# Sixteen units of the first FFN product inside the last attention period, a reordered first phase, and ternary weights by way of int32

**Profile.** One profiled execution on the slowest core, in us unless ns is written; L12 is line 12 of the kernel. 1 busy time (PEld: TensorE's weight loads), 2 busy tenths in 40 slices (PEclk: granted clock), 3 DMA queues, 4 the chain that ended last, 5 costly groups with the idle time before them and its releaser, 6 DMA issues.

```text
span 2315.7 us, 35817 instructions; the slowest of 8 cores (2308.4 to 2315.7 us)
## 1 busy us (share of the span) xinstructions
PE 1912.3 (83%) x11984; PEld 1062.6 (46%) x11984; DVE 1602.7 (69%) x2247; ACT 1068.5 (46%) x1621; POOL 367.8 (16%) x544
## 2 busy tenths in 40 slices
PE   0111586999999999998589899999898979999997
PEld 0111353667575675756344444444344434444443
DVE  3567653775766766655749999999977556868682
ACT  3878135666666665656644444444378500000000
POOL 0000001000000001010111111111121241515150
PEclk9755697999999999998689999999999989999998
DMA  9998476677677777666845555666699785757561
GB/s 311 335 328 280 129 259 235 228 252 243 222 240 243 241 244 241 221 220 233 294 142 185 177 189 185 193 203 200 200 295 318 251 294 192 233 173 235 178 232 45
DMA packets 90020, 527.84 MB, mean 228 GB/s; under 512 B 12528, under 2 KB 12784, under 8 KB 38640
## 3 DMA queue, kind: packets, MB, share of 16 engines
q1 hardware_dynamic: 38448, 264.42, 34.4%
q0 software_dynamic: 46784, 244.35, 31.6%
q10 hardware_dynamic: 4608, 16.78, 2.6%
HBM read 475.17 MB, written 50.33 MB: 227 GB/s over the span
## 4 chain that ended last, share of the span: by engine, by line
PE 51%; DVE 17%; DMA 15%; issue 10%; ACT 5%; DVEq 1%; POOL 0%; SPq 0%; ACTq 0%; POOLq 0%
PE bk L1262 17%; PE ac L1105 8%; PE ac L1092 8%; PE ac L1098 5%; DMA ss<-w 4%; PE bk L1220 3%; DMA ss<-wa 3%; DVE wr L510 3%; DVE wr L513 3%; DMA hq_d<-qb 3%; PE tp L1138 2%; PE op L1151 2%; PE sp L1125 2%; DMA ws<-wa 2%; DVE zz L721 2%
## 5 line engine op out<-in xcount | busy, mean ns | idle before, releaser
L1220 PE MATMUL bk<-wr,xf 128*128 128x512 bf16 x2048 | 453.0, 384 | 20.1 <-DVE wr L513 18.8
L1262 PE MATMUL bk<-w2q,hqT 128*128 128x512 bf16 x2048 | 451.8, 382 | 20.6 <-DVE w2q L513 13.7
L862 ACT ACTIVATE ss<-ss 128x2048 f32<-128x2048 f32 x162 | 309.1, 1908 | 127.7 <-DMA ss<-w 86.5
L1262 PEld LDWEIGHTS bk<-w2q,hqT 128*128 128x128 bf16 x2048 | 201.3, 98 | 270.8 <-issue 36.2
L1220 PEld LDWEIGHTS bk<-wr,xf 128*128 128x128 bf16 x2048 | 201.4, 99 | 267.8 <-issue 34.8
L936 ACT ACTIVATE pr<-sp,nb,qs 128x2048 bf16<-128x2048 f32 (+7 forms) x128 | 167.8, 1311 | 199.0 <-DVE nb L689 198.3
L686 DVE TENSOR_REDUCE mx<-sp 128x1 f32<-128x2048 f32 (+7 forms) x128 | 173.7, 1357 | 100.4 <-PE sp L1126 99.7
L1105 PE MATMUL ac<-wq,xqT 128*128 128x256 bf16 x2048 | 234.6, 275 | 9.9 <-ACT vv L915 6.5
L1092 PE MATMUL ac<-xqT,wq 128*128 128x512 bf16 x1024 | 234.1, 385 | 6.3 <-DVE wq L513 6.0
L513 DVE SCALAR_TENSOR_TENSOR wr<-ws,wsc,wr 128x1024 bf16<-128x1024 f32 x160 | 205.5, 1285 | 16.7
L1105 PEld LDWEIGHTS ac<-wq,xqT 128*128 128x128 bf16 x2048 | 200.1, 99 | 34.9 <-issue 10.9
(11 more groups left out here) (142 smaller groups left out, 2399.4 us busy)
## 6 DMA issues: line engine op xcount, KB each, us to landing
ss<-w POOLq DMA_DIRECT2D x128, 1024.0 KB, 7.0
ws<-w SPq DMA_DIRECT2D x128, 1024.0 KB, 5.9
ws<-wa SPq DMA_DIRECT2D x78, 1024.0 KB, 10.5
ss<-wa SPq DMA_DIRECT2D x18, 1024.0 KB, 17.0
xs<-x_all POOLq DMA_DIRECT2D x16, 1024.0 KB, 17.9
ss<-wp POOLq DMA_DIRECT2D x16, 1024.0 KB, 6.7
h_d<-hr POOLq DMA_DIRECT2D x128, 128.0 KB, 2.4
ws<-wp SPq DMA_DIRECT2D x16, 1024.0 KB, 6.9
```

Source lines behind the costliest of these rows:

```text
L862: a.activation(buf[:, :], buf[:, :], AF.Abs, accum_out=cs[:, n:n + 1]).then_inc(a_sum.sem, a_sum.up(n))
L1220: m = te.matmul(bk[u % 6][:, :], xf[t][:, cc * P:(cc + 1) * P], wr[f % 2][:, cc * 512:(cc + 1) * 512], start=(cc == 0), stop=(cc == CC - 1))
L1262: m = te.matmul(bk[t][:, :], hqT[q][t][:, (fc % 16) * P:(fc % 16 + 1) * P], w2q[n % 4][:, e * 512:(e + 1) * 512], start=(fc == 0), stop=(f ...
```

**Starting point.**

- median of 3 runs: 2326.2 us (2321.08 to 2327.79)
- profiled execution: 2317.22 us, its span 2315.7 us
- busy share of TensorE, VectorE, ScalarE: 83%, 69%, 46%
- one unit of 16 matmuls of 512 columns, in the chain of waits: 3.45 us
- first product of group 0 starts: 272.94 us
- last attention period: about 1077 to 1173 us
- first FFN product: 1173 to about 1659 us
- second FFN product: about 1885 to the end

**Task.**

```python
xn = layernorm(x)                                   # x: (4, 2048, 2048) float32
# attention: every weight w becomes clip(round(w / mean|w|), -1, 1) * mean|w|  (ternary),
# every activation row becomes clip(round(v * 127 / max|v|), -128, 127) * max|v| / 127
q, k, v = split(bitlinear(xn, w_qkv))               # 16 heads of 128
o = softmax(causal(q @ k.T / sqrt(128))) @ v
attn = bitlinear(o, w_proj)
# FFN: each bitlinear layer-norms its input, quantizes it in the same way, adds a bias
h = gelu(bitlinear(layernorm(xn), w1) + b1)         # 2048 -> 8192, exact gelu
ffn = bitlinear(layernorm(h), w2) + b2              # 8192 -> 2048
out = x + attn + ffn
```

**Patch.** Units 0 to 15 of the first FFN product are issued in slots 2 to 15 of the last attention period, into the two PSUM banks that the q, k and v units used; VectorE's part of each follows in its slot, and ScalarE's Gelu and square come two units at a time. The buffers of the ternary weights move, four of their pieces are made ternary a period earlier and the last 16 sums of pieces move out of the last period into the seven before it. In the first phase the reading of weights starts after four tiles of x, four sums stand in a step where six stood (the other 16 after the steps), and the row of scales bck is made step by step. A weight is made ternary by multiplying with the reciprocal of its scale, a minimum with 1, a conversion to int32 in place, and a maximum with -1 into bf16, where two comparisons stood. The projection's inputs are quantized two blocks later (f = 3 to 10). Cut to its core:

```diff
+def early(s):
+    return range(16 * (s - 2) // 14, 16 * (s - 1) // 14) if s >= 2 else range(0)
+def early_gelu(s):
+    return range(early(s).start // 2 * 2 - 2, early(s).start // 2 * 2) if (
+        s >= 3 and early(s).start // 2 > early(s - 1).start // 2) else range(0)
...
+    wi = [at(f"wi{i}", 2048, I32, 152 + 8 * i) for i in range(3)]
-    wr = [at(f"wr{i}", CC * 512, BF16, 32 + 16 * i) for i in range(2)]
+    wr = [at(f"wr{i}", CC * 512, BF16, (128, 48)[i]) for i in range(2)]
-    rmx = at("rmx", NT * 512, BF16, 128)
-    rmn = at("rmn", NT * 512, BF16, 136)
+    rmx = at("rmx", NT * 512, BF16, 32)
+    rmn = at("rmn", NT * 512, BF16, 40)
-    w2q = [at(f"w2q{i}", 2048, BF16, 32 + 4 * i) for i in range(4)]
+    w2q = [at(f"w2q{i}", 2048, BF16, 128 + 4 * i) for i in range(4)]
...
 # SyncE
             for n in range(NA):
+                if n == 0:
+                    s.wait_ge(ld_x.sem(3), ld_x.full(3))
...
-            for n in range(NA, NA + 3):
+            for n in range(NA, NA + 7):
                 load_piece(n)
...
 # VectorE: tern_half
-                v.tensor_scalar(dst, src, wsc[:, 4 + col:5 + col], None,
-                                ALU.is_lt).then_inc(v_tern.sem, v_tern.up())
+                near = wi[n % 3][:, lo:hi]
+                v.tensor_scalar(near, ws[n % 3][:, lo:hi], wsc[:, 4 + col:5 + col], 1.0, ALU.mult,
+                                ALU.min).then_inc(v_tern.sem, v_tern.up())
                 v.wait_ge(v_tern.sem, v_tern.n)
-                v.scalar_tensor_tensor(dst, src, wsc[:, 8 + col:9 + col], dst,
-                                       ALU.is_gt, ALU.subtract).then_inc(v_tern.sem, v_tern.up((n, h)))
+                v.tensor_scalar(piece_dst(n, lo, hi), near, -1.0, None,
+                                ALU.max).then_inc(v_tern.sem, v_tern.up((n, h)))
...
 # VectorE: first phase
             for k in range(NP + 2):
                 if k >= 2:
                     x_quant(k - 2)
+                if 1 <= k <= NP:
+                    x_scale(k - 1)
+                    v.wait_ge(v_small.sem, v_small.at(("xsc", k - 1)))
+                    bck_diag(k - 1)
                 if k < NP:
                     x_stats(k)
-                if 1 <= k <= NP:
-                    x_scale(k - 1)
                 if k >= 2:
                     x_evac(k - 2)
+                    bck_evac(k - 2)
-            for q in range(4):
-                if q >= 1:
-                    v.wait_ge(p_bc.sem, p_bc.at(q - 1))
-                for i in range(4):
...
 # VectorE: attention
+                    if sg == 112:
+                        wscale_sum(2, NA + N1, NA + N1 + NPJ)
+                        wscale_sum(3, NA + N1 + NPJ, 192)
+                        wscale_fin(2, ac[0][:, 0:1], float(C * C), 1.0e-5)
+                        wscale_fin(3, ac[1][:, 0:1], float(C * F), 1.0e-8)
...
-                        if n < NA:
+                        if n < NA + 4:
                             tern_half(n, k % 2)
...
                 elif sg < NSLOT:
-                    tern_half(NA + s // 2, s % 2)
+                    if s < 4:
+                        tern_half(NA + 4 + s, 0)
+                        tern_half(NA + 4 + s, 1)
+                    for u in early(s):
+                        z_evac(u)
+                    if s >= 8:
+                        tern_half(NA + 8 + (s - 8) // 2, s % 2)
+                    for u in early_gelu(s - 1):
+                        run_ext(u)
...
-            for u in range(16 * NT):
+            for u in range(16, 16 * NT):
...
 # ScalarE: first phase
             for k in range(NP + 1):
+                if k >= 1:
+                    for n in range(4 * (k - 1), 4 * (k - 1) + 2):
+                        sum_a(n)
+                    x_scaled(k - 1)
                 if k < NP:
-                    for n in range(6 * k, 6 * k + 3):
+                    x_center(k)
+                if k >= 1:
+                    for n in range(4 * (k - 1) + 2, 4 * k):
                         sum_a(n)
-                    x_center(k)
-                    for n in range(6 * k + 3, 6 * k + 6):
-                        sum_a(n)
-                if k >= 1:
-                    x_scaled(k - 1)
+            for n in range(4 * NP, NA):
+                sum_a(n)
...
 # ScalarE: first group, attention
-            for n in range(10, 16):
-                sum_b(n)
-                if n < 12:
-                    qv_evac(0, 8 + n)
...
-                if sg < NSLOT:
-                    sum_b(16 + sg)
+                if sg < 112:
+                    for n in range(10 + 134 * sg // 112, 10 + 134 * (sg + 1) // 112):
+                        sum_b(n)
...
+                elif sg < NSLOT:
+                    for u in early_gelu(s):
+                        gelu(u)
+                        square(u)
...
 # TensorE
                 n = 6 * gr + (0 if j < 4 else 1 if j < 6 else 2 if j < 10 else 3 if j < 12 else 5)
-                te.wait_ge(v_tern.sem, v_tern.at((n, 1)))
+                te.wait_ge(v_tern.sem, v_tern.at((n, 0 if n < 4 else 1)))
...
+            def ffn_unit(u):
+                f, t = divmod(u, NT)
+                if u < 2:
+                    te.wait_ge(v_small.sem, v_small.at(("wsc", 3)))
+                elif u < 16:
+                    te.wait_ge(v_z.sem, v_z.at(divmod(u - 2, NT)))
+                elif u < 22:
+                    if u == 21:
+                        te.wait_ge(a_o.sem, a_o.at(NSLOT - 1))
+                else:
+                    te.wait_ge(v_z.sem, v_z.at(divmod(u - 6, NT)))
+                if f == 0:
+                    te.wait_ge(ld_xf.sem(t), ld_xf.full(t))
+                acc = ac[u % 2] if u < 16 else bk[(u - 16) % 6]
+                for cc in range(CC):
+                    if t == 0 and cc % 4 == 0:
+                        te.wait_ge(v_tern.sem, v_tern.at((NA + 4 * f + cc // 4, 1)))
+                    m = te.matmul(acc[:, :], xf[t][:, cc * P:(cc + 1) * P],
+                                  wr[f % 2][:, cc * 512:(cc + 1) * 512],
+                                  start=(cc == 0), stop=(cc == CC - 1))
+                m.then_inc(p_f.sem, p_f.up((f, t)))
...
                 if g < 7:
                     for j in fillers(s):
                         unit(g + 1, j)
+                elif sg < NSLOT:
+                    for u in early(s):
+                        ffn_unit(u)
```

More of the change, by code:

```diff
@@ L11 @@
 BF16 = mybir.dt.bfloat16
+I32 = mybir.dt.int32
 AF = mybir.ActivationFunctionType
@@ L214, in build_once @@
     with contextlib.ExitStack() as st:
-        st.enter_context(nc.psum_tensor("xT_again", [P, 2048], F32))
-        bcp = [st.enter_context(nc.psum_tensor(f"bcp{i}", [P, 512], F32)) for i in range(2)]
+        st.enter_context(nc.psum_tensor("xT_again", [P, 3072], F32))
+        bcp = st.enter_context(nc.psum_tensor("bcp", [P, 512], F32))
         scp = st.enter_context(nc.psum_tensor("scp", [P, 512], F32))
@@ L335, in _ @@
                 s.dma_start(out=xf[t][:, :], in_=xf_d[t, :, :]).then_inc(ld_xf.sem(t), 16)
-            for n in range(NA + 3, NA + 84):
+            for n in range(NA + 7, NA + 84):
                 load_piece(n)
@@ L375, in _ @@
                 g.dma_start(out=ss[n % 2][:, :], in_=piece_src(NA + n)).then_inc(ld_sum2.sem(n), 16)
-                if n >= 34 and (n - 34) % 16 == 0:
-                    store_o((n - 34) // 16)
-            store_o(7)
+                if n in (32, 52, 71, 90, 109, 128):
+                    store_o((n - 32) // 19)
             def load_b1(f):
@@ L387, in _ @@
             load_b1(1)
-            for q in range(2):
-                g.wait_ge(st_o.sem(6 + q), st_o.full(6 + q))
+            store_o(6)
             for u in range(16 * NT):
@@ L393, in _ @@
                     load_b1(f + 1)
-                if t == 0 and 1 <= f <= 8:
-                    q = f - 1
+                if u == early_gelu(15).stop:
+                    store_o(7)
+                    for q in range(2):
+                        g.wait_ge(st_o.sem(6 + q), st_o.full(6 + q))
+                if t == 0 and 3 <= f <= 10:
+                    q = f - 3
                     if q >= 2:
@@ L492, in tern_half @@
                     f = (n - NA) // 4
-                    if h == 0 and f < 2:
+                    if f == 0 and h == 0:
+                        v.wait_ge(p_u.sem, p_u.at((7, LASTUNIT[n - NA])))
+                    elif h == 0 and f < 2:
                         v.wait_ge(p_u.sem, p_u.at((7, 19)))
@@ L525, in wscale_fin @@
                 v.wait_ge(v_small.sem, v_small.n)
[L526 to L529, removed]
+                v.reciprocal(wsc[:, 4 + col:5 + col], wsc[:, col:col + 1]).then_inc(
+                    v_small.sem, v_small.up(("wsc", col)))
                 v.wait_ge(v_small.sem, v_small.n)
@@ L613, in x_evac, with bck_diag, bck_evac @@
                                   xT[4 + hh][:, :]).then_inc(v_xT.sem, v_xT.up((p, 2, hh)))
-            v.wait_ge(ld_const.sem, ld_const.at("all"))
```

(120 more changed lines are left out.)

79 lines of the change are left out of this document (16 added, 63 removed).

**Forecast.** Three stretches decide: reading before the first product, the wait before the second scores, and VectorE's pace in the first FFN product. 2326 - 30 - 20 - 80 + 6 + 10 = 2212 us, range 2184 to 2252.

**Outcome.** Change in run time: -2.4%.

The changed kernel takes 2268.4 us (median of 4 runs, 2261.9 to 2277.5) against 2324.9 us for the kernel before on the same chip: a ratio of 0.9761, 95% interval 0.9723 to 0.9798. It was forecast at 2212, with a range of 2184 to 2252. The direction was right and half of the gain was missing: 56 us in place of 114.

A forecast was written before the change was run, and what follows sets the result against it.

The forecast's parts named there:

- First phase: Up to the first product: x ahead of weights, bck folded in, reading ends near 225 us, product starts near 243: minus 30.
- The FFN stretch: First FFN product after attention: TensorE sets the pace with int32, 112 units in about 405 us against 486: minus 80.
- The start: Wait of 18.95 us before the second scores loses most of its cause, and ternary halves are cheaper: minus 20.
- cheaper ternary halves: Part of the minus 20 before the second scores; no separate size given.
- The seven fuller periods: Seven attention periods before the last take 1.2 sums a slot: plus 10.
- The last period: Last attention period: its sums go to earlier slots, 55 us of units come in; put at 102 us, plus 6.
- Gelu between Exps: Last attention period: units come in with Gelu between Exps, within the period put at 102 us; no separate size.
- a way to a slower kernel: int32 passes at 1.28 us, FFN unit 4.15, attention slots stretched some 60 us, start not faster: about 2365 us; slower 0.03.
- the 19 us of transposes and short waits: First FFN product: estimated addition to 386 us for 112 units at 3.45, giving about 405.

**Why the gain was real and half of what was forecast.**

**The main cause of the measured outcome.** The 56 us come from two parts of the change, the reordered first phase and the int32 form of the ternary weights. A kernel with only these two took 2271.1 us against 2332.9 for the kernel before beside it (ratio 0.9725, 0.9695 to 0.9755); the whole change took 2268.4 against 2324.9 (0.9761, 0.9723 to 0.9798). In the kernel with the two parts alone the first product starts 27 us earlier than before and the FFN stretch is 28 us shorter (452.6 us for its 128 units against 480.1, medians of the eight cores). Moving the 16 units into the last attention period, the part that the change is named after, nets nothing that can be measured. Beside that kernel it takes 53 us out of the FFN stretch (399.3 us for 112 units) and pays 39 us in the seven periods (753.7 against 714.5) and 18 us in the last (113.3 against 95.7). On the slowest cores it is 57 us against 51 and 16.

**Where the payment is made.** Before the last period can take units, the sums of the later weights must be finished, since VectorE's results of these units lie in the two buffers that the sums are loaded into. So 134 sums stand in 112 slots where 112 stood, 1.2 a slot; 16 of the 22 more come from the last period and 6 from the first group of units. ScalarE works in the order of its program, and each sum waits for a load that was issued only when the sum two places earlier was done. Its waits for such loads grew from 45.8 to 124.2 us over the seven periods, the Exp of the next row tile stands behind them, and the periods went from 99 to 106-114 us. With one full sum a slot and nothing else changed the kernel took 2228.8 us, 40 us less; with all the sums but half-sized loads 2226.8 us; with full loads but half-length sums 2232.3 us. So neither the waits nor the work of the sums is to blame alone: either one halved is enough, and the periods are long only when both are there in full.

On TensorE's side the 49.5 us of the seven periods are 32 us more of waits for ScalarE (27.8 to 59.7 us) and 17.6 us more of busy time, 697.3 against 679.6, for the same number of products (5525 and 5522). The granted clock of the stretch was 0.97 in place of 0.99.

**The steps of the forecast, one by one.**

- First phase, forecast -30: right in its number, -27.3, by two misses that cancel. The forecast expected the reading to end near 225 us and the first product 18 us behind it. ScalarE summed the last piece at 239.3 us, 14 us late, and the first product followed 6 us later, at 245.6. What it had right is the direction: before, the last piece was summed at 223.6 us and the chain of x with its row of scales took 49 us more; now that chain runs ahead of the last weights, and the scale of the weights is what TensorE waits for (52 us before its product for the scale, at 241.8 us).
- The FFN stretch, forecast -80: right, -86.6 on the slowest cores and -80.8 as the median. The claim that VectorE set the pace with comparisons and TensorE would with int32 was tested: with the comparisons back the stretch took 429.1 us in place of 395.6 (medians 426.1 and 399.3) and the kernel 2302.0 us. So 34 us of the result are the int32 form. As medians of the cores 27 us of it lie in this stretch and 11 in the last period, which took 124.7 us with comparisons and 113.3 with int32. The other part of the stretch's gain is the moved units.
- Behind this gain is the time of a pass over a ternary half. With one tensor source (f32 to int32 in place) it took 0.75 us for 1024 columns, with two tensor sources 1.28 us. The Trainium skill's page "VectorE: DVE Perf Modes", section "Mode 2×_2P — use both read ports for one tensor", says that an operation with one tensor source in SBUF runs at twice the rate even in fp32, which one with two tensor sources can't. The trace agrees in the direction, 1.7 times, and shows it for the pair f32 to int32 too.
- The start, forecast -20, from the wait of 18.95 us in front of the second scores and from cheaper ternary halves: the wait went (2.88 us now), but the first group of units took as long as before (87.5 us, 86.9), and the first period gave only 9 us, 118.7 to 109.4. With one full sum a slot it was 101.4 us, and with the sums of the first group left where they were it stayed at 116.9 us. So a saving of 17 us is there, and it goes with the six sums moved out of the first group, as was argued; half of it went into the denser sums. That cheaper ternary halves would speed up the first group was wrong.
- The seven fuller periods, forecast +10: this is the step that failed, with +49.5 (median +39.6). The mechanism (denser sums) was named, but the forecast gives no working for its size beyond the average of 1.2 sums a slot. The number that was needed was the time of one turn of the ring: 7.0 us from issue to landing (the median before and after) plus 2.1 us of sum, for two pieces, is over 4.5 us a piece, against 5.2 us that a slot of 6.2 us leaves for one. An estimate from these rows would have called that nearly full, with nothing left for the two sums that stand in one slot of five.
- The last period, forecast +6: +16.3. The forecast named Gelu between Exps as a part of its length. It is not that: with Square in Gelu's place and one table load in place of 13 the period was 1 to 3 us shorter and the kernel 2271.6 us. TensorE has 93.6 us of work in the 115 us, up from 52 in 97. That is 42 us more, though the products of the units take 60 us there: attention's own products went from 52 to 34 us, at a granted clock of 0.90 where it was 0.63. TensorE's waits for an Exp fell from 34.4 to 8.0 us, and those for VectorE's copies of the transposed probabilities rose from 9.1 to 12.6. That the comparisons made the period 11 us longer points to VectorE as well. Which order of VectorE's work would remove these waits was not tried.
- The table loads in this trace take 1283 ns each, and the next activation starts right behind (a load at 1140.64 us, the Gelu at 1141.93). The Trainium skill, in "ScalarE: Activation LUTs", section "What ACT_TABLE_LOAD costs", gives 1283 ns for a table load and a drain of 1380 ns with it. The load agrees; the drain is not seen.

The forecast also gave a way to a slower kernel, 2365 us: int32 passes at the rate of the two-source comparison, and all slots stretched by half a microsecond. It was half present. The slots did stretch, by 0.44 us each over the seven periods, but the int32 passes kept the fast rate (0.75 and 0.70 us and not 1.28), so the FFN stretch fell in full. Its sum leaves out the 19 us of transposes and short waits that the main sum adds to the units; with them it is 2384.

What stays open: with one full sum a slot some cores still had a first period of 104 us and a third of 106 to 107 where others had 100 and 101, and the slowest core still waited 104 us for loads. The seventh period stayed at 102 to 108 us on all cores in all three kernels with lighter sums, against 99 before. In it stand the four ternary pieces made earlier and, at its end, the products for the last two scales, before which TensorE waits 5.0 us in the changed kernel; nothing was run on either. Nor was it tried to leave the six sums in the first group.

**What to carry to other kernels.**

When idle slots are to be filled with work from later, count what has to leave them or come earlier to make room: here the sums that moved cost 40 of the 57 us that the move saved on the slowest cores. For a ring of buffers compare one turn, load latency plus use, divided by the number of buffers, with the time between uses, and not the engine's busy share. A wait in the queue of an engine that also does the critical step can cost as work does: taking 76 us of waits out of ScalarE's seven periods brought back 48 us, taking 111 us of work out of them 39 us. Test a bundle of changes by taking out the part that it is named after: here the two side changes were the whole gain, within the noise.

**What was not expected of the hardware.**

- Halving a load from 1 MB to 512 KB cut its time from issue to landing only from 7.0 to 4.8 us (median), not to half. That was still enough to bring ScalarE's waits for loads back to where they were, 48 us against 46 before.
- Table loads of ScalarE, 16.7 us in a period of 114 us, cost at most 3 us there; the engine was busy for 63.2 of 115 us, the loads among them.
- The ternary passes have a higher mean in the second FFN product: 0.88 us for the pass into bf16 against 0.70 in the first, and 1.47 against 1.28 for the second comparison before. The median is the same in both (0.69 and 1.28 us); 22 of the 128 int32-to-bf16 passes take 1.6 to 2.4 us. In the trace of the changed kernel each of these 22, and each of the 24 long ones among the passes into int32, overlaps an addition on GpSimd (64 additions stand in this stretch), while of the 209 short passes only 5 do. No run tested this.
